# Which PSUM banks the last batch uses in the tail of the first half of a two-layer transformer kernel

## The chip, the cores and the metric

One core of a Trainium2 chip runs the whole program. Its engines are TensorE (PE; its weight loads are shown as PEld), VectorE (DVE), ScalarE (ACT), GpSimd (POOL) and SyncE (SP), which here only issues transfers. Each has a queue of its own that it works off in order, and they wait for each other by semaphores. The metric is the time of one execution on the device in microseconds (us).

## The reference

Two post-norm layers on `x` of 8 batches x 512 tokens x 256 channels, all in float32. Cut to what matters:

```python
x = layernorm(x + attn0(x))        # 16 heads of 16, causal; then a layer norm of its own with gamma, beta
x = layernorm(x + ffn0(x))         # x @ ternary(W).T * scale
x = layernorm(x + attn1(x))        # 16 query heads, 4 key heads, normalised q and k, rotary, window of 128
x = layernorm(x + ffn1(x))         # 8 heads with 8 routed experts each, top 2
```

```python
# attn1
q = q / (norm(q) + 1e-6); k = k / (norm(k) + 1e-6)
q = q * cos + rotate_half(q) * sin; k = k * cos + rotate_half(k) * sin
mask = (cols <= rows) & (cols > rows - 128)
attn = softmax(where(mask, q @ k.T / 4, -inf))
y = (attn @ v) @ Wproj.T
```

## The kernel before

The program has two halves, one after the other. `first_layers` does attn0, ffn0, attn1 and the routing gates of ffn1 for all batches; `routed_heads` does ffn1. The change is in `first_layers` alone.

**Order.** `first_layers` is a software pipeline written by hand. `places` counts places upwards, and at each place every stage is called for each batch `b` with `r = place - 64 * b`. A table of numbers says at which `r` each step is issued, so every engine's queue is fixed. Batch `b` is 64 places behind batch `b-1`, and it takes some 335 places in all; so about five batches are in work at a time, and the last one (`b = 7`) runs out with ever fewer beside it. The stages are:

- r = 0 to 80: the first attention. `maxima` makes row maxima (banks `MXB`), `scores` the scores and the weighted values (banks `STB`, `OTB`).
- r = 86 to 150: the middle. `BACK_AT` turns the attention's output back, tile by tile (L1060), VectorE divides it (L784, L786) into `o`. `TURNS_AT` turns `o`, `x1` and `x2` (L954) and ScalarE copies them to `tTm` (L614). `OUT_AT` (weights `wo`), `FFN_AT` (`tern`) and `QKV_AT` (`w1`) are products (L959), read by VectorE (L812, L832) or ScalarE (L634, L635). VectorE also takes sums of squares (L862).
- r = 157 to 228: the window attention, four tiles `t` of 128 queries, 16 places apart. Three groups of head transposes (L954 from `split`), each copied by ScalarE to `q1` or `k1` (L670); then 4 (t = 0) or 8 scores (L1119), each 128x512 in a bank of its own, ScalarE's exponential (L682), GpSimd's mask (L538, L541), and the product of weights and values for each four (L1109, bank `WVB`). ScalarE copies its result (L675), TensorE turns it back (L1125, `WVB`), VectorE divides it into `o1` (L784, L786).
- r = 232 to 261: the late part. Turns of `o1` and later of `x3` (L954, bank `WVB`, copied by L689), the projection (`wp`, L959, `MIDB`), the residual sum (L919), a layer norm (GpSimd L509 to L514, ScalarE L693), and the logits of the gates (`wsel`, L959, `MIDB`, read by L704). The gates follow on VectorE and GpSimd (`gate_part`, L68 to L112).

So in the last batch's middle its places are shared with the window attention of batches 5 and 6, and in its own window with batch 6's late part and gates.

**Banks.** PSUM has eight banks of 512 floats per partition, named in one line:

```python
MXB, STB, OTB, MIDB, SCB, WVB = (0, 1), (2, 3), 4, 5, 6, 7
```

Before TensorE writes a bank it calls `take(bank)`, which waits for the signal of the last reader of that bank, as kept in `read`:

```python
def take(bank):
    for signal, count in read.get(bank, ()):
        pe.wait_ge(signal, count)
```

All steps of the middle, of the projection and of the logits use `MIDB`. The head transposes use `SCB`. The scores use `SCB`, and `WVB` for the second and fourth (`SIDE_AT = (1, 3)`). `MXB` and `STB` are used by the first attention only, `OTB` by it and by the first projections of a batch.

Of the kernel before, what the change touches and what calls it, by code (L numbers as in the profile page):

```python
# [11 lines left out]
P = 128  # L12
# [113 lines left out]
def first_layers(nc, dram, kept):  # L126

    ctx = ExitStack()
    with ctx:
# [225 lines left out]
        def bank_of_step(k):  # L355

            return WVB if k in SIDE_AT else SCB
# [197 lines left out]
        def _(act):  # L555
# [53 lines left out]
            def middle(b, r):  # L609
                for n, at in enumerate(TURNS_AT):  # L610
                    for k in range(DK):
                        if r == at[k] + 1:
                            act.wait_ge(tr_ps, 6 * b + 2 * n + k + 1)
                            a.activation(tTm[:, k, :], ps[:, MIDB, :], ACT.Copy).then_inc(tr_sb, 1)  # L614
# [11 lines left out]
                for t, at in enumerate(QKV_AT):  # L626
                    if r == at + 1:
# [6 lines left out]
                        a.activation(qkv[:, t, :], ps[:, MIDB, 0:QKV], ACT.Copy).then_inc(qkv_ready, 1)  # L634
                        a.activation(sq[:], ps[:, MIDB, 0:QK], ACT.Square).then_inc(sq_ready, 1)  # L635
# [7 lines left out]
            def window(b, r):  # L643
                for t in range(NT):
# [19 lines left out]
                    for n, at in enumerate(T1_AT):  # L664
                        if c == at + 1:
# [4 lines left out]
                            a.activation(to, ps[:, SCB, :].rearrange("p (j q) -> p j q", q=P), ACT.Copy).then_inc(t1_a, 1)  # L670
# [6 lines left out]
                    if 0 <= k < (2 * KV if t else KV):  # L677
# [4 lines left out]
                        a.activation(p1T[:, e1 % RING1, :], ps[:, bank_of_step(k), :], ACT.Exp, scale=ATT_SCALE).then_inc(exp1_ready, 1)  # L682
# [26 lines left out]
        def _(dve):  # L709
# [90 lines left out]
            def middle(b, r):  # L800
                for t, at in enumerate(BACK_AT):
                    if r == at + 1:
                        if b:
                            dve.wait_ge(tr_ps, 6 * (b - 1) + 2)
                        normalised(0, t, NT * b + t + 1, on_ps, rden, rden_ready, MIDB, o, o_ready)
                for t in range(NT):
                    half = slice(t % 2 * D, (t % 2 + 1) * D)
                    if r == OUT_READ_AT[t]:
# [3 lines left out]
                        v.tensor_tensor(out=z[:, t, :], in0=ps[:, MIDB, half], in1=bo[:], op=ALU.add).then_inc(z_ready, 1)  # L812
# [16 lines left out]
                    if r == FFN_READ_AT[t]:  # L829
                        dve.wait_ge(ffn_ps, NT * b + (t | 1) + 1)  # L830
                        dve.wait_ge(x1_ready, NT * b + t + 1)
                        v.scalar_tensor_tensor(out=z[:, t, :], in0=ps[:, MIDB, half], scalar=tscale[:, 1:2], in1=x1[:, t, :],  # L832
# [109 lines left out]
        def _(pe):  # L942
# [48 lines left out]
            def maxima(b, r):  # L991
# [6 lines left out]
                if 0 <= r < UNITS:  # L998
# [5 lines left out]
                    if count >= 2:  # L1004
# [5 lines left out]
                       start=False, stop=True).then_inc(mx_ps, 1)  # L1010
                n = r - TURN_AT
# [42 lines left out]
            def middle(b, r):  # L1054
                for t, at in enumerate(BACK_AT):
                    if r == at:
                        pe.wait_ge(ot_ready, NG * b + NG)
                        take(MIDB)
                        for c in range(NG):
                            last = nc.tensor.transpose(ps[:, MIDB, c * P:(c + 1) * P], oTs[:, c, t * P:(t + 1) * P], ident[:])  # L1060
                        last.then_inc(on_ps, 1)
                        read[MIDB] = [(o_ready, NT * b + t + 1)]
# [826 lines left out]
```

## Time and profile before

| | us |
|---|---|
| median of three runs | 3143.86 (3143.39 to 3143.93) |
| the profiled execution | 3137.28 |
| its span on the core | 3135.6 |
| PE busy | 2941.9 (94%) |
| DVE busy | 2444.6 (78%) |
| ACT busy | 1556.6 (50%) |
| POOL busy | 1477.1 (47%) |
| granted TensorE clock, mean | 0.974 |

The last 2088 us, in which TensorE is nearly always busy, are the second half. The first half ends at about 1047 us. The profile's slices show the place where TensorE has most idle time, between about 840 and 1047 us, and where its granted clock is lowest.

### The profile page before, as it was taken

What the parts mean: (1) busy time and instruction counts of PE and PEld (TensorE: products, weight loads), DVE (VectorE), ACT (ScalarE), POOL (GpSimd) and SP (SyncE); (2) the same over time, 40 slices, a digit from 0 to 9 for tenths busy, and PEclk for the clock granted to TensorE, in tenths of its full rate; (3) what the DMA queues carried; (4) which work ended last, traced back from release to release, by engine and by line L of the source; (5) the groups of instructions that cost most, each with busy time, mean ns of one, the idle gap of its engine ahead of it and who ended that gap; (6) DMA issues with size and microseconds to landing.
All of it is one profiled execution on the core that took longest, in us unless ns stands there. A gap on an engine that the chain in (4) does not pass through costs nothing.

```text
span 3135.6 us, 47123 instructions
## 1 busy us (share of the span) xinstructions
PE 2941.9 (94%) x14690; PEld 2279.0 (73%) x14690; DVE 2444.6 (78%) x6473; ACT 1556.6 (50%) x3726; POOL 1477.1 (47%) x2111
## 2 busy tenths in 40 slices
PE   7989999999776799999999999999999999999996
PEld 4566666666443588888888888888888888888775
DVE  4566687677553598888888888888888888888886
ACT  2457666766654244444444444444444444444454
POOL 1223444444433155455555555455555555555555
PEclk8999999999987799999999999999999999999998
DMA  3222212221110311110101010110111010101111
GB/s 123 84 70 69 94 56 66 96 69 47 36 68 24 131 39 43 58 41 28 71 28 41 27 71 28 41 58 31 38 58 41 28 71 28 41 28 71 34 41 61
DMA packets 62281, 170.70 MB, mean 54 GB/s; under 512 B 12496, under 2 KB 26064, under 8 KB 51408
## 3 DMA queue, kind: packets, MB, share of 16 engines
q1 hardware_dynamic: 62032, 167.69, 15.3%
q8 instruction: 118, 1.93, 0.2%
q14 instruction: 131, 1.07, 0.1%
HBM read 131.73 MB, written 35.39 MB: 53 GB/s over the span
## 4 chain that ended last, share of the span: by engine, by line
PE 61%; DVE 4%; issue 1%; ACT 1%; POOL 1%; ACTq 0%; POOLq 0%; DVEq 0%
PE psB L1743 52%; PE psB L1826 6%; PE psB L1816 3%; DVE vacc L1606 1%; DVE pTB L1655 1%; DVE room L1606 0%; DVE vacc L1602 0%; DVE nmaxB L1649 0%; DVE statsC L1712 0%; DVE rounds L1645 0%; POOL total L1443 0%; DVE room L1602 0%; ACT pTB L1525 0%; ACT late L1556 0%; DVE late L77 0%
## 5 line engine op out<-in xcount | busy, mean ns | idle before, releaser
L1743 PE MATMUL psB<-whl,rounds 128*128 128x512 f32 x6144 | 1446.7, 391 | 6.2 <-DVE vacc L1606 3.9
L1743 PEld LDWEIGHTS psB<-whl,rounds 128*128 128x128 f32 x6144 | 1148.4, 188 | 247.8 <-DVE vacc L1606 6.7
L1506 ACT ACTIVATE room<-psB,go 128x256 f32<-128x256 f32 x1024 | 422.0, 471 | 351.3 <-PE psB L1743 347.5
L1443 POOL TENSOR_TENSOR total<-room 128x256 f32<-128x256 f32 x256 | 189.3, 739 | 782.7 <-ACT room L1506 773.0
L1606 DVE SCALAR_TENSOR_TENSOR vacc<-psB,gs,vacc 128x128 f32<-128x128 f32 x1536 | 434.9, 342 | 30.2 <-PE psB L1743 28.6
L1443 POOL TENSOR_TENSOR total<-total,room 128x256 f32<-128x256 f32 x512 | 388.2, 758 | 86.9 <-ACT room L1506 29.6
L773 DVE TENSOR_REDUCE nmx<-psA 128x1 f32<-128x128 f32 (+3 forms) x512 | 245.1, 485 | 226.8 <-PE psA L1009 224.6
L1516 ACT ACTIVATE rounds<-vsum 128x128 fp32r<-128x128 f32 x256 | 79.6, 311 | 449.9 <-DVE vsum L1641 449.9
L599 ACT ACTIVATE room<-psA 128x384 f32<-128x384 f32 (+1 forms) x384 | 197.8, 522 | 115.0 <-PE psA L1032 97.2
L1606 DVE SCALAR_TENSOR_TENSOR room<-psB,go,room 128x256 f32<-128x256 f32 x512 | 222.0, 474 | 27.8 <-PE psB L1743 27.8
L1008 PE MATMUL psA<-rounds 128*128 128x256 f32 (+2 forms) x512 | 220.6, 432 | 20.9 <-DMA rounds<-rounds 13.2
L1520 ACT ACTIVATE probsB<-psB,nmaxB 128x512 f32<-128x512 f32 x256 | 176.6, 690 | 100.8 <-DVE nmaxB L1649 100.8
L1602 DVE TENSOR_SCALAR room<-psB,go 128x256 f32<-128x256 f32 x512 | 222.3, 475 | 4.9 <-PE psB L1743 0.9
L504 POOL TENSOR_SCALAR_AFFINE_SELECT room<-room 128x256 f32<-128x256 f32 x256 | 112.5, 446 | 236.8 <-ACT room L599 236.1
L1448 POOL TENSOR_TENSOR total<-total,room 128x256 f32<-128x256 f32 x256 | 189.1, 739 | 38.4 <-DVE room L1623 1.8
L1826 PE MATMUL psB<-pTB,rounds 128*128 128x512 f32 x768 | 192.7, 400 | 11.6 <-DVE pTB L1655 11.6
L1743 PE MATMUL psB<-rounds 128*128 128x512 f32 x768 | 201.4, 397 | 0.0
L1743 PE MATMUL psB<-rounds,whl 128*128 128x512 f32 x768 | 187.0, 393 | 4.4 <-DVE whl L1575 4.4
L1602 DVE TENSOR_SCALAR vacc<-psB,gs 128x128 f32<-128x128 f32 x512 | 155.0, 344 | 38.7 <-PE psB L1743 36.4
L1649 DVE TENSOR_REDUCE nmaxB<-psB 128x1 f32<-128x512 f32 x256 | 175.1, 684 | 7.0
L1826 PEld LDWEIGHTS psB<-pTB,rounds 128*128 128x128 f32 x768 | 143.2, 190 | 50.6 <-DVE pTB L1655 15.6
L1743 PEld LDWEIGHTS psB<-rounds,whl 128*128 128x128 f32 x768 | 145.3, 189 | 36.8 <-PEq L1735 4.7
(189 smaller groups left out, 4692.7 us busy)
## 6 DMA issues: line engine op xcount, KB each, us to landing
rounds<-routed_input SPq DMA_DIRECT2D x65, 1024.0 KB, 4.8
rounds<-split_heads SPq DMA_DIRECT2D x384, 64.0 KB, 2.3
room<-in_wf SPq DMA_DIRECT2D x8, 2304.0 KB, 10.0
split_heads<-raw SPq DMA_DIRECT2D x30, 512.0 KB, 2.8
routed_input<-xhl SPq DMA_DIRECT2D x8, 1024.0 KB, 4.2
x_in<-in_x SPq DMA_DIRECT2D x8, 512.0 KB, 4.2
x<-in_x SPq DMA_DIRECT2D x8, 512.0 KB, 4.7
routed_residual<-x SPq DMA_DIRECT2D x8, 512.0 KB, 2.6
```

Source lines behind the costliest of these rows:

```text
L599: a.activation(pT[:, 2 * g % SLOTS + i, to:to + width], ps[:, bank_of_score(g, s), first:first + width], ACT.Exp).then_inc(exp_ready, 1)
L773: v.tensor_reduce(out=nmx[:, g % 2, column:column + 1], in_=ps[:, MXB[count % 2], 0:(qt + 1) * P], axis=AX.X, op=ALU.max, negate=True).the ...
L1008: mm(bank[:, 0:columns], q4[:, head, qt * P:(qt + 1) * P], k4[:, head, 0:columns], start=True, stop=False)
L1443: g.tensor_tensor(out=total[:], in0=weighted[:, 0, :] if k == 1 else total[:], in1=weighted[:, k, :], op=ALU.add).then_inc(added, 1)
L1448: g.tensor_tensor(out=total[:], in0=total[:], in1=part[:, t, 0, :], op=ALU.add).then_inc(added, 1)
L1506: a.activation(weighted[:, k, :], ps[:, RING + c % NRING, e * D:(e + 1) * D], ACT.Copy, scale=go[:, t, 2 * pair + e:2 * pair + e + 1]).the ...
L1520: a.activation(probs[:, qt % 2, :], ps[:, PROJ + qt % 2, :], ACT.Exp, bias=nmax[:, qt:qt + 1], accum_out=rowsum[:, qt:qt + 1]).then_inc(ex ...
L1602: v.tensor_scalar(out=dst, in0=src, scalar1=scale, scalar2=None, op0=ALU.mult).then_inc(gated, 1)
L1606: v.scalar_tensor_tensor(out=dst, in0=src, scalar=scale, in1=dst, op0=ALU.mult, op1=ALU.add).then_inc(gated, 1)
L1649: v.tensor_reduce(out=nmax[:, qt:qt + 1], in_=ps[:, PROJ + qt % 2, :], axis=AX.X, op=ALU.max, negate=True).then_inc(max_ready, 1)
L1743: last = mm(out, stationary(s), moving(m), start=(k == 0), stop=(k == n - 1))
L1826: last = mm(ps[:, CTX, :], vhl[:, st, kt, :], pT[:, m, kt, :], start=(k == 0), stop=(k == NT * len(TERMS) - 1))
```

## The change

For the last batch alone, three functions choose other banks than for the rest. The middle's sixteen tiles are numbered `i` (back-transposes 0 to 3, turns of `o` 4 and 5, output products 6 and 7, turns of `x1` 8 and 9, ffn products 10 and 11, turns of `x2` 12 and 13, QKV products from 14 on) and go round `MIDB`, both `MXB` and both `STB`. The window's scores go round `MXB` and `STB`, so they use neither `SCB` nor `WVB`. The second group of head transposes goes to `OTB`. TensorE also notes the last reader of `MXB` now. The readers on ScalarE and VectorE are given the same banks; nothing else of them changes. Before this, `MXB` had no entry in `read`.

```diff
-        def bank_of_step(k):
+        def bank_of_step(b, k):
 
-            return WVB if k in SIDE_AT else SCB
+            return (*MXB, *STB)[k % 4] if b == B - 1 else WVB if k in SIDE_AT else SCB
+
+        def bank_of_heads(b, n):
+
+            return OTB if b == B - 1 and n == 1 else SCB
+
+        def bank_of_middle(b, i):
+
+            return (MIDB, *MXB, *STB)[i % 5] if b == B - 1 else MIDB
...
+                    read[MXB[count % 2]] = [(max_ready, count + 1)]
...
                 for t, at in enumerate(BACK_AT):
                     if r == at:
                         pe.wait_ge(ot_ready, NG * b + NG)
-                        take(MIDB)
+                        bank = bank_of_middle(b, t)
+                        take(bank)
...
-                            take(MIDB)
-                            turn(MIDB, 0, lambda t: src[:, t, k * P:(k + 1) * P]).then_inc(tr_ps, 1)
-                            read[MIDB] = [(tr_sb, 6 * b + 2 * n + k + 1)]
+                            bank = bank_of_middle(b, 4 + 4 * n + k)
+                            take(bank)
+                            turn(bank, 0, lambda t: src[:, t, k * P:(k + 1) * P]).then_inc(tr_ps, 1)
+                            read[bank] = [(tr_sb, 6 * b + 2 * n + k + 1)]
...
+                            bank = bank_of_middle(b, 6 + 4 * n + t // 2)
                             if t % 2 == 0:
-                                take(MIDB)
+                                take(bank)
...
-                        take(MIDB)
-                        width(ps[:, MIDB, 0:QKV], tTm, w1, QKV, t).then_inc(qkv_ps, 1)
-                        read[MIDB] = [(sq_ready, NT * b + t + 1)]
+                        bank = bank_of_middle(b, 14 + t)
+                        take(bank)
+                        width(ps[:, bank, 0:QKV], tTm, w1, QKV, t).then_inc(qkv_ps, 1)
+                        read[bank] = [(sq_ready, NT * b + t + 1)]
...
-                            take(SCB)
-                            turn(SCB, 0, lambda u: split[:, HG * n + u, :].bitcast(F32)).then_inc(t1_ps, 1)
-                            read[SCB] = [(t1_a, 3 * count + n + 1)]
+                            bank = bank_of_heads(b, n)
+                            take(bank)
+                            turn(bank, 0, lambda u: split[:, HG * n + u, :].bitcast(F32)).then_inc(t1_ps, 1)
+                            read[bank] = [(t1_a, 3 * count + n + 1)]
...
-                        take(bank_of_step(k))
+                        take(bank_of_step(b, k))
...
-                        read[bank_of_step(k)] = [(exp1_ready, STEPS1 * b + FIRST1[t] + k + 1)]
+                        read[bank_of_step(b, k)] = [(exp1_ready, STEPS1 * b + FIRST1[t] + k + 1)]
```

The order of instructions is the same on all engines; what differs is for what TensorE waits. Three places show it. In each row the waits that the instruction carries stand in brackets (line numbers of the changed kernel are 9 to 15 higher).

TensorE in the last batch's middle, from the first turn of `o` to the first output product, before:

```order
L954 MATMUL psA<-ident,o 128x128 [waits o_ready]
L954 MATMUL psA<-ident,o 128x128 x3
L954 MATMUL psA<-ident,o 128x128 [waits tr_sb,o_ready]
L954 MATMUL psA<-ident,o 128x128 x3
L954 MATMUL psA<-ident,split 128x128 [waits t1_a,lo1_ready,hi1_ready]
L954 MATMUL psA<-ident,split 128x128 x3
L1125 MATMUL psA<-ident,oT1 128x128 [waits ot1_ready]
L1125 MATMUL psA<-ident,oT1 128x128 x3
L959 MATMUL psA<-wo,tTm 128x256 [waits tr_sb]
```

The same place in the changed kernel:

```order
L963 MATMUL psA<-ident,o 128x128 [waits exp_ready,o_ready]
L963 MATMUL psA<-ident,o 128x128 x3
L963 MATMUL psA<-ident,o 128x128 [waits o_ready]
L963 MATMUL psA<-ident,o 128x128 x3
L963 MATMUL psA<-ident,split 128x128 [waits t1_a,lo1_ready,hi1_ready]
L963 MATMUL psA<-ident,split 128x128 x3
L1140 MATMUL psA<-ident,oT1 128x128 [waits ot1_ready]
L1140 MATMUL psA<-ident,oT1 128x128 x3
L968 MATMUL psA<-wo,tTm 128x256 [waits o_ready,tr_sb]
```

The second turn no longer waits for ScalarE's copy of the first (`tr_sb`); the first one now waits for the first attention's last exponentials (`exp_ready`), and the output product for the division (`o_ready`) of a bank used two turns ago.

TensorE at the start of the last batch's window (tile 0), from the second group of head transposes to the first projection of batch 6, before:

```order
L954 MATMUL psA<-ident,split 128x128 [waits t1_a,lo1_ready,hi1_ready]
L954 MATMUL psA<-ident,split 128x128 x3
L1125 MATMUL psA<-ident,oT1 128x128 [waits ot1_ready]
L1125 MATMUL psA<-ident,oT1 128x128 x3
L954 MATMUL psA<-ident,split 128x128 [waits t1_a,lo1_ready,hi1_ready]
L954 MATMUL psA<-ident,split 128x128 x3
L1119 MATMUL psA<-q1,k1 128x512 [waits t1_a]
L1119 MATMUL psA<-q1,k1 128x512 [waits o1_ready]
L954 MATMUL psA<-ident,o1 128x128 [waits exp1_ready,o1_ready]
L954 MATMUL psA<-ident,o1 128x128 x3
L1119 MATMUL psA<-q1,k1 128x512 [waits exp1_ready]
L1119 MATMUL psA<-q1,k1 128x512 [waits tre_sb]
```

In the changed kernel:

```order
L963 MATMUL psA<-ident,split 128x128 [waits ot_ready,lo1_ready,hi1_ready]
L963 MATMUL psA<-ident,split 128x128 x3
L1140 MATMUL psA<-ident,oT1 128x128 [waits ot1_ready]
L1140 MATMUL psA<-ident,oT1 128x128 x3
L963 MATMUL psA<-ident,split 128x128 [waits t1_a,lo1_ready,hi1_ready]
L963 MATMUL psA<-ident,split 128x128 x3
L1134 MATMUL psA<-q1,k1 128x512 [waits sq_ready,t1_a]
L1134 MATMUL psA<-q1,k1 128x512 [waits sq_ready]
L963 MATMUL psA<-ident,o1 128x128 [waits o1_ready]
L963 MATMUL psA<-ident,o1 128x128 x3
L1134 MATMUL psA<-q1,k1 128x512 [waits tr_sb]
L1134 MATMUL psA<-q1,k1 128x512 [waits sq_ready]
```

The late turn of `o1` lost its wait for the scores' exponentials (`exp1_ready`), the scores lost theirs for exponentials and for the late turn's copy (`tre_sb`); in their place stand signals of the middle (`sq_ready`, `tr_sb`) and, for the head transposes, of the first attention (`ot_ready`).

TensorE in tile 1 of the last batch's window, from the first score to the second turn of `x3`, before:

```order
L1119 MATMUL psA<-q1,k1 128x512 [waits t1_a]
L1119 MATMUL psA<-q1,k1 128x512 [waits o1_ready]
L1119 MATMUL psA<-q1,k1 128x512 [waits exp1_ready]
L954 MATMUL psA<-ident,x3 128x128 [waits exp1_ready,x3_ready]
L954 MATMUL psA<-ident,x3 128x128 x3
L1119 MATMUL psA<-q1,k1 128x512 [waits tre_sb]
L1119 MATMUL psA<-q1,k1 128x512 [waits exp1_ready]
L954 MATMUL psA<-ident,x3 128x128 [waits exp1_ready,x3_ready]
```

In the changed kernel:

```order
L1134 MATMUL psA<-q1,k1 128x512 [waits exp1_ready,t1_a]
L1134 MATMUL psA<-q1,k1 128x512 [waits exp1_ready] x2
L963 MATMUL psA<-ident,x3 128x128 [waits o1_ready,x3_ready]
L963 MATMUL psA<-ident,x3 128x128 x3
L1134 MATMUL psA<-q1,k1 128x512 [waits exp1_ready] x2
L963 MATMUL psA<-ident,x3 128x128 [waits tre_sb,x3_ready]
```

The second turn waits for the copy of the first in place of an exponential, and the fourth score, which stood behind that copy, waits for an exponential four scores back.

## Rows read from the trace of the kernel before

**Rows 1.** Table of stretches: busy us by engine, granted clock, DMA share, GB/s.

```profile
838.00:1047.00 209.00, 138.11 (x559) 77.06 (x557) 90.80 (x235) 100.62 (x232) 70.80 (x106) 0.76 0.11 43
1047.00:3135.00 2088.00, 2047.98 (x9472) 1691.76 (x9472) 1800.65 (x4829) 934.35 (x2275) 1107.58 (x1447) 0.99 0.13 47
```

**Rows 2.** Waits of PE, 838 to 1047 us: sum, times, longest.

```profile
PE psA L1119 <- ACT p1T L682: 16.2, 20, 3.1
PE psA L954 <- ACT x L693: 12.1, 3, 5.9
```

**Rows 3.** Timeline, last batch's middle: start, us, instruction, [idle before <-releaser].

```profile
846.59 1.08 PE L1060 MATMUL psA<-ident,oTs 128*128 128x128 f32 x4 [0.71 <-DVE o L786]
...
857.16 1.06 PE L954 MATMUL psA<-ident,o 128*128 128x128 f32 x4
...
859.00 1.09 PE L954 MATMUL psA<-ident,o 128*128 128x128 f32 x4 [0.78 <-ACT tTm L614]
...
865.89 1.97 PE L959 MATMUL psA<-wo,tTm 128*128 128x256 f32 x8 [0.33 <-DVE z L812]
```

**Rows 4.** Timeline, copy of a QKV product.

```profile
923.86 0.49 ACT L634 ACTIVATE qkv<-psA 128x384 f32<-128x384 f32 x1 [1.38 <-DVE ss L862]
```

**Rows 5.** Timeline of PE, head transposes of the window's tile 0.

```profile
941.75 1.11 PE L954 MATMUL psA<-ident,split 128*128 128x128 f32 x4
943.64 1.09 PE L954 MATMUL psA<-ident,split 128*128 128x128 f32 x4 [0.78 <-ACT q L670]
944.52 1.06 PE L1125 MATMUL psA<-ident,oT 128*128 128x128 f32 x4
945.51 1.09 PE L954 MATMUL psA<-ident,split 128*128 128x128 f32 x4
947.38 1.19 PE L1119 MATMUL psA<-q,k 128*128 128x512 f32 x2 [0.78 <-ACT k L670]
```

**Rows 6.** Timeline, scores of tile 0 and late turns of batch 6.

```profile
948.18 1.09 ACT L682 ACTIVATE p1T<-psA 128x512 f32<-128x512 f32 x2 [0.95 <-PE psA L1119]
...
949.41 1.09 PE L954 MATMUL psA<-ident,o 128*128 128x128 f32 x4 [0.84 <-ACT p1T L682]
...
950.53 0.60 ACT L689 ACTIVATE tTe<-psA 128x512 f32<-128x512 f32 x1 [1.27 <-PE psA L954]
...
951.18 0.79 PE L1119 MATMUL psA<-q,k 128*128 128x512 f32 x1 [0.26 <-ACT tTe L689]
...
952.75 1.09 PE L954 MATMUL psA<-ident,o 128*128 128x128 f32 x4 [0.78 <-ACT p1T L682]
...
954.53 3.78 PE L959 MATMUL psA<-wp,tTe 128*128 128x256 f32 x8 [0.69 <-ACT tTe L689]
```

**Rows 7.** Timeline of PE, scores of tile 1 and turns of `x3`.

```profile
971.10 1.22 PE L1119 MATMUL psA<-q,k 128*128 128x512 f32 x2 [0.69 <-ACT tTe L689]
972.67 1.09 PE L954 MATMUL psA<-ident,x 128*128 128x128 f32 x4 [0.35 <-ACT p1T L682]
...
974.53 1.92 PE L1109 MATMUL psA<-p1T,v1aug 128*32 128x512 f32 x8 [0.35 <-ACT tTe L689]
```

**Rows 8.** Timeline: head transposes of tile 2; a gate operation in tile 3.

```profile
983.93 0.63 PE L954 MATMUL psA<-ident,split 128*128 128x128 f32 x4 [0.78 <-ACT q L670]
...
985.35 0.63 PE L954 MATMUL psA<-ident,split 128*128 128x128 f32 x4 [0.34 <-ACT q L670]
...
1011.80 1.26 POOL L73 TENSOR_TENSOR late<-late,rank 128x512 f32<-128x512 f32 x1
```

**Rows 9.** Timeline: the same instructions at two levels or beside other work.

```profile
985.81 1.95 PE L959 MATMUL psA<-wsel,tTe 128*128 128x128 f32 x16
...
1040.09 3.78 PE L959 MATMUL psA<-wsel,tTe 128*128 128x128 f32 x16 [0.69 <-ACT tTe L689]
...
853.74 2.44 DVE L903 TENSOR_TENSOR split<-qn,split 128x32 fp32r<-128x32 f32 x2
...
897.86 0.29 DVE L903 TENSOR_TENSOR split<-qn,split 128x32 fp32r<-128x32 f32 x2
```

More of the change, by code:

```diff
@@ L613, in middle @@
                             act.wait_ge(tr_ps, 6 * b + 2 * n + k + 1)
-                            a.activation(tTm[:, k, :], ps[:, MIDB, :], ACT.Copy).then_inc(tr_sb, 1)
+                            a.activation(tTm[:, k, :], ps[:, bank_of_middle(b, 4 + 4 * n + k), :], ACT.Copy).then_inc(tr_sb, 1)
                 for t in range(NT):
@@ L633, in middle @@
                             act.wait_ge(ss_ready, NT * b + t)
-                        a.activation(qkv[:, t, :], ps[:, MIDB, 0:QKV], ACT.Copy).then_inc(qkv_ready, 1)
-                        a.activation(sq[:], ps[:, MIDB, 0:QK], ACT.Square).then_inc(sq_ready, 1)
+                        a.activation(qkv[:, t, :], ps[:, bank_of_middle(b, 14 + t), 0:QKV], ACT.Copy).then_inc(qkv_ready, 1)
+                        a.activation(sq[:], ps[:, bank_of_middle(b, 14 + t), 0:QK], ACT.Square).then_inc(sq_ready, 1)
                 if r == NORMS_AT + 1:
@@ L811, in middle @@
                             dve.wait_ge(x2_ready, NT * (b - 1) + t + 1)
-                        v.tensor_tensor(out=z[:, t, :], in0=ps[:, MIDB, half], in1=bo[:], op=ALU.add).then_inc(z_ready, 1)
+                        v.tensor_tensor(out=z[:, t, :], in0=ps[:, bank_of_middle(b, 6 + t // 2), half], in1=bo[:], op=ALU.add).then_inc(z_ready, 1)
                     if r == OUT_READ_AT[t] + 1:
@@ L831, in middle @@
                         dve.wait_ge(x1_ready, NT * b + t + 1)
-                        v.scalar_tensor_tensor(out=z[:, t, :], in0=ps[:, MIDB, half], scalar=tscale[:, 1:2], in1=x1[:, t, :],
+                        v.scalar_tensor_tensor(out=z[:, t, :], in0=ps[:, bank_of_middle(b, 10 + t // 2), half], scalar=tscale[:, 1:2], in1=x1[:, t, :],
                                                op0=ALU.mult, op1=ALU.add).then_inc(z_ready, 1)
@@ L1057, in middle @@
                         pe.wait_ge(ot_ready, NG * b + NG)
-                        take(MIDB)
+                        bank = bank_of_middle(b, t)
+                        take(bank)
                         for c in range(NG):
-                            last = nc.tensor.transpose(ps[:, MIDB, c * P:(c + 1) * P], oTs[:, c, t * P:(t + 1) * P], ident[:])
+                            last = nc.tensor.transpose(ps[:, bank, c * P:(c + 1) * P], oTs[:, c, t * P:(t + 1) * P], ident[:])
                         last.then_inc(on_ps, 1)
-                        read[MIDB] = [(o_ready, NT * b + t + 1)]
+                        read[bank] = [(o_ready, NT * b + t + 1)]
                 sources = ((o, o_ready), (x1, x1_ready), (x2[b % 2], x2_ready))
@@ L1077, in middle @@
                                 pe.wait_ge(tern_ready, 6)
+                            bank = bank_of_middle(b, 6 + 4 * n + t // 2)
                             if t % 2 == 0:
-                                take(MIDB)
-                            width(ps[:, MIDB, t % 2 * D:(t % 2 + 1) * D], tTm, rhs, D, t).then_inc(done, 1)
-                            read[MIDB] = [(z_ready, 12 * b + z_done + t + 1)]
+                                take(bank)
+                            width(ps[:, bank, t % 2 * D:(t % 2 + 1) * D], tTm, rhs, D, t).then_inc(done, 1)
+                            read[bank] = [(z_ready, 12 * b + z_done + t + 1)]
                 for t, at in enumerate(QKV_AT):
```

8 lines of the change are left out of this document (4 added, 4 removed).

## The prediction

> **What bounds the kernel now.** I read the table of stretches first [rows 1]. From 1047 us on the second layer's experts run with TensorE busy 2048 of 2088 us at a granted clock of 0.99: nothing of the change is in there, and its length is taken as fixed. The 209 us before, from 838 to 1047 us, are the tail of the first half, in which no batch behind the last one fills the gaps: TensorE is busy 138 us at a mean clock of 0.76, ScalarE 101, VectorE 91, GpSimd 71. No engine is full, so this stretch is as long as a chain of short steps that hand over to each other, and TensorE's queue, in a fixed order, is what ties them together. The second view is TensorE's waits in that stretch [rows 2]. The largest, 16.2 us in 20 times, is a score matmul (L1119) waiting for the exponential (ACT L682); a transpose waiting for the layer norm on ScalarE (L693) has 12.1 us. Only the first kind can be a wait for a bank; the second is for data. The third view is the timeline of the tail, from which all terms below come.
>
> What matters there is which waits are for a PSUM bank still being read, and whether the engine that reads it would have been late anyway. Each term is "how much earlier does the next thing on the path start", followed along TensorE's queue. As every engine's order is fixed and no transfer is waited for in this stretch up to its end, a shift that reaches the path is carried to 1047 us.
>
> **The change part by part.** No instruction is added, removed or moved on any engine; bank numbers and TensorE's waits are all that differs, so nothing has a cost of its own.
>
> *Back-transposes and first turn of the last batch.* A back-transpose waits 0.71 us until VectorE has divided the tile before it out of the same bank [rows 3]; with another bank it follows at once and what stands behind it comes 0.7 earlier. Of the other two tiles the first one's wait is covered (behind it stands a score whose exponential ScalarE starts only after two table loads), and the last has none. **0.7.** The two turns of `o` start 1.84 us apart (857.16 and 859.00), the second after 0.78 of waiting for ScalarE's copy [rows 3]. Two groups of four transposes that don't wait for each other start 0.88 apart at this clock (943.64, 944.52 in [rows 5]). **1.84 - 0.88 = 1.0.** ScalarE's second copy keeps up, since its first is over by then. The third output product waits 0.33 for VectorE's reads of the first two [rows 3]: **0.3.** The turns of `x1` and `x2` show no bank wait; their neighbours do the waiting. **0.**
>
> *The four QKV products.* Two of them wait for ScalarE's squares. But ScalarE's next copy had itself waited 1.38 for VectorE's sum of squares of the tile before [rows 4], long after the product was there. What ends last is the ping-pong of ScalarE and VectorE, and only the fourth product, which ends just ahead of its copy, can give anything: **0.1**, between nothing and the 0.33 that the nearest wait of this kind has [rows 3].
>
> *Head transposes, window tile 0.* The three groups start at 941.75, 943.64 and 945.51 with the turn back of batch 6 between (944.52) [rows 5]. With the second group in bank OTB it starts 0.88 after the first, the turn back 0.88 later, the third group another 0.88: 2.64 for 3.76. **1.1**, and the first score, 947.38, with it.
>
> *Scores, window tile 0.* Here the change does most. Scores and the two late turns of batch 6's `o1` share bank WVB, so that from the first score to the first projection 7.15 us pass (947.38 to 954.53) though ScalarE has six pieces of some 0.55 to 0.60 to do [rows 6]. The chain is: two exponentials, late turn (waits 0.84 for them), its copy, a score that waits 0.26 for the copy, its exponential, the second late turn (waits 0.78 for that), its copy, the projection. With the scores out of WVB, counted from the first score: it ends at 0.8 and the first late turn, issued behind two scores, at 1.9; the exponentials run 0.8 to 1.9, the copy to 2.5; the second late turn needs only that copy, so 2.7 to 3.8, while ScalarE does the other two exponentials (2.5 to 3.7); second copy to 4.4; projection at 4.6. **7.15 - 4.6 = 2.5.** This is the term with the longest working; if ScalarE's two late exponentials fell ahead of the copy it would be 1.4.
>
> *Tile 1.* The same meeting, with the turns of `x3`. The fourth score waits 0.69 for ScalarE's copy, and the second turn 0.35 for the exponential behind it, starting at 972.67; the product of weights and values waits 0.35 for that turn's copy and starts at 974.53 [rows 7]. Afterwards the two scores run while the copy does, and the second turn starts when the copy is over, at 971.1 to 971.2: 1.5 earlier. ScalarE has room for two exponentials (1.1) before the turn is done. **1.4.** The first turn waits for the layer norm and gains nothing.
>
> *Tiles 2 and 3.* The head transposes wait 0.78 and 0.34 for ScalarE's copies [rows 8]; the same pair of waits stands in tile 3. Of 1.12 I take **1.0 each**. The scores gain nothing: their first five exponentials already run without a gap, and the product of weights and values waits for GpSimd's masks, made one after another. In the last tile the exponential of the eighth score could come one copy's length (0.6) earlier, but a gate operation of GpSimd, 1.26 long, stands between the seventh and the eighth mask [rows 8]. **0.**
>
> After tile 3 the projections, the norm, the last turns and the logits keep their banks. Sum: 0.7 + 1.0 + 0.3 + 0.1 + 1.1 + 2.5 + 1.4 + 1.0 + 1.0 = **9.1 us**. The profiled execution took 3137.28 us (span 3135.6), so it would take 3128.2. The median of the runs shown is 3143.86, 6.6 more than the profiled one; the steps are the same, so I predict 3143.9 - 9.1 = **3134.8 us**.
>
> **The rivals.** *The clock turns against it (slower).* The eight logit products (sixteen rows) take 1.95 us in one place and 3.78 in another [rows 9]: the levels 2.4 and 1.2 GHz. A mean of 0.76 in the tail [rows 1] says that about 0.52 of it is at the full level. The full level there stands behind transposes in close succession (983.93, 985.35 in [rows 8]), and the change closes gaps, which speaks against a fall. But stretches could land otherwise: were the full level lost in the whole tail, 0.52 x 138 = 72 us of work would take twice as long, half of it in the open (the stretch has 71 us of gaps to hide it): 3134.8 + 36 = 3171. The point from which it decides is 15.4 us lost (9.1 and the 6.3 that can be measured), about a fifth of that work. The Trainium skill (TensorE: Matmul & The Clock Gate, A second HAM failure mode: psum-queue depth-cycling) tells of a kernel that cycled through PSUM banks, idled briefly between groups and so went back and forth between clock levels; by that rule this rival is what the change would bring. It also says of double-buffering in PSUM, in the part on oscillation before, that it gave a warm kernel nothing. The trace shows the back and forth already in a kernel with single banks. Chance 0.04.
>
> *The clock turns for it.* Tile 0's first projections run at the low level (3.78 us for eight rows 256 wide [rows 6], as long as the sixteen 128 wide above); should a denser queue raise the clock there and in the masks' products beside it, 2 to 5 us more come off: 3130 to 3133. Chance 0.17.
>
> *Half of it is hidden anyway (same).* Each of my terms assumes that ScalarE, VectorE and GpSimd are free at the new time. VectorE's small subtractions (L903) take 0.29 us for two in one place and 2.44 in another, where a long GpSimd operation runs beside them [rows 9]: a shifted meeting of these two costs about 2. Two such meetings, or the term of tile 0 at 1.4 and half of the small ones covered, leave some 4.5: 3139.4, a difference below what can be measured. By the Trainium skill (SBUF — State Buffer, SBUF: two separate sides) the two engines share a pair of ports under an exclusive lock; the rows agree, 2.44 against 0.29. Chance 0.23.
>
> *It doesn't reach the end.* If something that doesn't move set the start of the second half, all would be absorbed: 3143.9. The load of the expert weights is issued when the last batch's window opens, far ahead, and the last stored tensor depends on the last turns, which do move. Chance 0.02.
>
> **How the numbers follow.** The forecast, 7 to 12 us off, has 0.54. A measurement of this kernel tells about 0.2% (6.3 us) from no change. Faster by more: 0.54 and the 0.17 of the better clock, less 0.01 = 0.70; within 0.2%: 0.23 + 0.02 and that 0.01 = 0.26; slower 0.04. The range must leave out 2 in 10: from 3130.0 (the better clock mostly in) to 3141.0 (most of the half-hidden case in).
>
> **What would show it.** In the changed kernel's profile: the stretch from the first back-transpose of the last batch to the start of the second half is 200 instead of 209 us, the rest the same within 2; the second turn of `o` starts 0.9 behind the first; the first projection after tile 0's first score comes 4.6 instead of 7.15 later; in tile 1 the second `x3` turn starts 0.9 instead of 1.57 behind the fourth score; head transposes of the last batch have one wait, not two; the wait of scores for exponentials falls from 16.2 to about 9. The prediction is wrong if products of the tail show other durations than before (clock), if the waits come back as waits for GpSimd's masks or VectorE, or if the second half is what changed.

## The result, and the profile after

The changed kernel takes 3122.81 us (median of 4 runs, 3118.07 to 3124.64) against 3143.62 of the kernel before, run beside it: 0.9938 of it, interval 0.9926 to 0.9950, or 19.5 us less by this ratio. That is the direction forecast, at twice the size and below the range. Its profiled execution took 3118.07 us, with a span of 3116.4.

The table of stretches of the changed kernel, with the same columns as [rows 1]:

```profile
838.00:1028.00 190.00, 124.57 (x555) 73.58 (x553) 89.62 (x231) 99.13 (x231) 71.38 (x106) 0.78 0.12 48
1028.00:3116.00 2088.00, 2048.38 (x9472) 1692.42 (x9472) 1804.43 (x4829) 933.88 (x2274) 1106.53 (x1445) 0.99 0.13 47
```

The second half is as long as it was. The tail, from the last batch's first back-transpose to the second half's first product, went from 839.75 to 1048.27 (208.5 us) before and from 837.63 to 1028.73 (191.1) now: 17.4 us less. The other 2 us of the two profiled executions lie ahead of the tail, in the part that the change leaves alone. Over all profiles of this study the tail starts anywhere from 837.6 to 844.7 us, so that is scatter.

The new thing in the first row is TensorE's busy time. It runs the same instructions, and they take 124.6 us where they took 138.1. With the same start and end as the tail itself the figures are 124.9 and 137.4: 12.5 of the 17.4 us have left the busy time and only 4.9 the gaps.

TensorE's waits in the tail, as in [rows 2] (sum, times, longest):

```profile
PE psA L1124 <- POOL p1T L550: 13.5, 6, 3.4
PE psA L963 <- ACT x L702: 12.9, 3, 5.9
PE psA L1134 <- ACT p1T L691: 12.6, 12, 3.1
PE psA L1124 <- POOL p1T L547: 4.0, 2, 2.3
```

Scores now wait 12.6 us for exponentials in 12 places where it was 16.2 in 20. Of the last batch's own scores one still waits, for 0.24 us, where nine had waited 5.0; all the others belong to earlier batches, which keep their two banks. Instead the products of weights and values wait longer for GpSimd's masks, 17.5 us in 8 places where it was 11.0 in 6. The prediction had both: that scores ahead of a mask gain nothing, and, among its signs of being wrong, that waits come back behind the masks. The wait for the norm is nearly as before (12.9, was 12.1).

The timeline answers to [rows 3], [rows 5] and [rows 6] as follows (start, us, instruction, idle before and releaser):

```profile
854.30 1.91 PE L963 MATMUL psA<-ident,o 128*128 128x128 f32 x8
...
857.71 1.38 PE L968 MATMUL psA<-wo,tTm 128*128 128x256 f32 x4
...
860.84 1.89 PE L968 MATMUL psA<-wo,tTm 128*128 128x256 f32 x8
...
935.70 1.66 PE L963 MATMUL psA<-ident,split 128*128 128x128 f32 x8
937.20 0.60 PE L1140 MATMUL psA<-ident,oT 128*128 128x128 f32 x4
937.63 0.60 PE L963 MATMUL psA<-ident,split 128*128 128x128 f32 x4
938.92 0.74 PE L1134 MATMUL psA<-q,k 128*128 128x512 f32 x2 [0.69 <-ACT k L679]
939.50 0.60 PE L963 MATMUL psA<-ident,o 128*128 128x128 f32 x4
939.85 0.71 PE L1134 MATMUL psA<-q,k 128*128 128x512 f32 x2
941.18 0.63 PE L963 MATMUL psA<-ident,o 128*128 128x128 f32 x4 [0.62 <-ACT tTe L698]
942.56 1.99 PE L968 MATMUL psA<-wp,tTe 128*128 128x256 f32 x8 [0.75 <-ACT tTe L698]
```

The waits that the change was to remove are gone: the two turns of `o` are one row of x8, so are the first two groups of head transposes (1.66 us for the eight, the clock rising among them), and the late turns stand among the scores with one wait left, for ScalarE's copy. But the rows are also shorter. Turns and head transposes took 1.09 to 1.11 us for four at 941 to 953 us before, and from the third group of head transposes on they take 0.60 to 0.63; the first projections took 3.78 and take 1.99. TensorE's clock is at its full level (2.4 GHz) where it was at the half (1.2 GHz).

How much earlier each place is reached, from the last batch's first back-transpose (839.75 before, 837.63 now):

| place | before | now | gained so far | of it forecast |
|---|---|---|---|---|
| first output product | 21.8 | 20.1 | 1.7 | 1.7 |
| first QKV product | 77.0 | 73.2 | 3.8 | 2.0 |
| head transposes of tile 0 | 102.0 | 98.1 | 3.9 | 2.1 |
| first score of tile 0 | 107.6 | 101.3 | 6.3 | 3.2 |
| first projection behind it | 114.8 | 104.9 | 9.9 | 5.7 |
| product of weights and values, tile 0 | 118.5 | 106.9 | 11.6 | 5.7 |
| the same, tile 1 | 134.8 | 121.2 | 13.6 | 7.1 |
| logits | 146.1 | 131.1 | 14.9 | 8.1 |
| first score of tile 3 | 163.8 | 148.6 | 15.2 | 9.1 |
| last projections' second half | 187.0 | 171.4 | 15.6 | 9.1 |
| second half's first product | 208.5 | 191.1 | 17.4 | 9.1 |

Between the last two lines of the table lie 1.8 us that no wait explains: the second half of the last projections, eight matmuls, took 3.75 us and now 1.97.

### The profile page after: what moved, and what is told of

Its sections match the earlier page's. It is cut to its first block, busy times and chain, and to the rows that moved or that the text cites. A ratio compares the mean times of both kernels' runs of the same rounds, so it can differ in the third digit from the quotient of the medians.

```text
span 3116.4 us, 47123 instructions
## 1 busy us (share of the span) xinstructions
PE 2926.9 (94%) x14690; PEld 2274.7 (73%) x14690; DVE 2449.1 (79%) x6473; ACT 1555.3 (50%) x3726; POOL 1476.1 (47%) x2111
## 3 DMA queue, kind: packets, MB, share of 16 engines
q8 instruction: 118, 1.93, 0.3%
q14 instruction: 131, 1.07, 0.1%
## 4 chain that ended last, share of the span: by engine, by line
PE 61%; DVE 4%; issue 1%; ACT 1%; POOL 1%; ACTq 0%; POOLq 0%; DVEq 0%
PE psB L1758 52%; PE psB L1841 6%; PE psB L1831 3%; DVE vacc L1621 1%; DVE pTB L1670 1%; DVE room L1621 0%; DVE vacc L1617 0%; DVE nmaxB L1664 0%; DVE statsC L1727 0%; DVE rounds L1660 0%; POOL total L1458 0%; DVE room L1617 0%; ACT pTB L1540 0%; ACT late L1571 0%; DVE late L77 0%
## 5 line engine op out<-in xcount | busy, mean ns | idle before, releaser
L1017 PE MATMUL psA<-rounds 128*128 128x256 f32 (+2 forms) x512 | 219.3, 430 | 22.1 <-DMA rounds<-rounds 13.9
L1841 PE MATMUL psB<-pTB,rounds 128*128 128x512 f32 x768 | 192.6, 400 | 11.6 <-DVE pTB L1670 11.6
L1841 PEld LDWEIGHTS psB<-pTB,rounds 128*128 128x128 f32 x768 | 143.3, 190 | 50.6 <-DVE pTB L1670 15.6
```

The source lines that it names most:

```text
L1017: mm(bank[:, 0:columns], q4[:, head, qt * P:(qt + 1) * P], k4[:, head, 0:columns], start=True, stop=False)
L1841: last = mm(ps[:, CTX, :], vhl[:, st, kt, :], pT[:, m, kt, :], start=(k == 0), stop=(k == NT * len(TERMS) - 1))
```

## The experiments

Theory A: the removed waits are worth what was forecast, some 9 us, and the other 8 come from the clock, which is granted sooner since gaps have closed. Theory B: the waits were sized too small and the clock is a bystander. The tail's length is always counted as above; 208.5 us before.

### The parts one by one

Each is the changed kernel with two of the three functions, or one, as before.

```diff
 # only_middle: scores and heads as before
-            return (*MXB, *STB)[k % 4] if b == B - 1 else WVB if k in SIDE_AT else SCB
+            return WVB if k in SIDE_AT else SCB
...
-            return OTB if b == B - 1 and n == 1 else SCB
+            return SCB
```

> Only the middle's tiles go round the banks; heads and scores keep theirs. Theory A (removed bank waits, plus a clock that is granted sooner where gaps close): from the last batch's first back-transpose to the second half's first product 208.5 us before, 191.1 in the changed kernel; here 2 us of waits and 1 to 2 of clock, so 204.5 to 206, and 3 to 4 off the whole. Theory B (my waits were sized too small and the clock is a bystander): the rows of the tail have the durations of before, and 4 to 5 come off by waits alone. Theory C (what was gained lies ahead of the tail): nothing comes off.

Measured: 0.9985 of the kernel before (0.9976 to 0.9993), some 4.7 us off; tail 205.9. The time fits both theories. By its rows 3.8 us were gained by the first QKV product, where the waits forecast 2.0, and 1.2 of that was lost again by the end of the tail.

```diff
 # only_heads: scores and middle as before
-            return (*MXB, *STB)[k % 4] if b == B - 1 else WVB if k in SIDE_AT else SCB
+            return WVB if k in SIDE_AT else SCB
...
-            return (MIDB, *MXB, *STB)[i % 5] if b == B - 1 else MIDB
+            return MIDB
```

> Only the second group of head transposes of the last batch goes to the first attention's bank. Theory A: 3 us of waits in tiles 0, 2 and 3 (1.1, 1.0, 1.0), and if the clock's rise at tile 0 hangs on the transposes standing close, the projections' 3.78 us fall to 1.99 and 2 to 5 more come off. Theory B: 3 off, and the first projections still take 3.78.

Measured: 0.9984 (0.9975 to 0.9992), 5.0 us; tail 202.7. The head transposes of tile 0 ran at the full level, yet the first projections still took 3.78 us: with the scores' gaps between, the clock had fallen again. Of the 5.8 us by which the tail is shorter, 1.8 stand at the second half of the last projections (1.97 us for 3.75), where this run removes no wait.

```diff
 # only_scores: heads and middle as before
-            return OTB if b == B - 1 and n == 1 else SCB
+            return SCB
...
-            return (MIDB, *MXB, *STB)[i % 5] if b == B - 1 else MIDB
+            return MIDB
```

> Only the scores of the last batch go round four banks. Theory A: 2.5 in tile 0 and 1.4 in tile 1 of waits, 3.9, and little or nothing by the clock, since the head transposes keep their gaps; the first projections may still take 3.78 us. Theory B: the same 3.9 or, if waits were undersized, 6, with durations unchanged.

Measured: 0.9976 (0.9966 to 0.9986), 7.5 us; tail 201.8. This run has the scores' new banks at the half level, which is the case that the prediction had worked out:

```profile
948.63 1.22 PE L1134 MATMUL psA<-q,k 128*128 128x512 f32 x2 [0.69 <-ACT k L679]
949.65 1.05 PE L963 MATMUL psA<-ident,o 128*128 128x128 f32 x4
950.36 1.20 PE L1134 MATMUL psA<-q,k 128*128 128x512 f32 x2
951.48 1.09 PE L963 MATMUL psA<-ident,o 128*128 128x128 f32 x4
953.26 3.78 PE L968 MATMUL psA<-wp,tTe 128*128 128x256 f32 x8 [0.69 <-ACT tTe L698]
```

From the first score to the first projection 4.63 us, forecast 4.6, where [rows 5, 6] have 7.15. The waits are worth 2.5 there. In the changed kernel the same instructions with the same waits need 3.64 (938.92 to 942.56), another 1.0 by the clock, and the projections behind them 1.8 less.

With 6.8 us in the tail this run gave more than the 3.9 of theory A, and more than the 6 that theory B allowed with durations unchanged. The durations did change: 1.8 us stand again at the second half of the last projections, 1.97 for 3.75, where no wait was removed.

```diff
 # no_heads: only the heads as before
-            return OTB if b == B - 1 and n == 1 else SCB
+            return SCB
```

> The changed kernel with the head transposes back in one bank. Theory A: loses 3.1 us of waits against the changed kernel, and the clock's part in tile 0 (up to 4) if the rise hangs on them: 194 to 198 us for the tail. Theory B: loses 3.1 alone, 194, with every row as long as in the changed kernel.

Measured: 0.9962 (0.9950 to 0.9974), 12 us off; tail 197.6, that is 6.5 longer than the changed kernel's, of which theory B allowed 3.1. But the expectation that the clock of tile 0 hangs on the heads was wrong:

```profile
939.04 1.12 PE L963 MATMUL psA<-ident,split 128*128 128x128 f32 x4
940.93 0.63 PE L963 MATMUL psA<-ident,split 128*128 128x128 f32 x4 [0.78 <-ACT q L679]
...
943.66 0.73 PE L1134 MATMUL psA<-q,k 128*128 128x512 f32 x2 [0.69 <-ACT k L679]
...
947.29 1.99 PE L968 MATMUL psA<-wp,tTe 128*128 128x256 f32 x8 [0.75 <-ACT tTe L698]
```

Without them the rise came anyway and the projections took 1.99. The clock was lost further on instead (the logits of batch 6 took 3.21 here, 1.95 in the changed kernel; the second half of the last projections 3.75, there 1.97).

```diff
 # no_scores: only the scores as before
-            return (*MXB, *STB)[k % 4] if b == B - 1 else WVB if k in SIDE_AT else SCB
+            return WVB if k in SIDE_AT else SCB
```

> The changed kernel with the scores back in their two banks: middle and head transposes only. By waits alone 2.1 + 3.1 = 5.2 off the kernel before. Theory A: the parts work together on the clock, so with the whole at about 20 and middle and heads alone at 4.7 and 4.7, this one is 9 to 12 off. Theory B: the sum of waits, 5 off.

Measured: 0.9971 (0.9960 to 0.9982), 9 us off, with a tail of 197.9; the projections took 3.78. The three parts alone sum to 4.7 + 5.0 + 7.5 = 17.2 us against 19.5, and middle and heads to 9.7 against 9. Within their intervals they add up; that they help each other on the clock, as the expectation had it, is not shown by the times. Each part by itself, though, gives more than its waits (2.1, 3.1 and 3.9), by the tails 2.6, 5.8 and 6.8.

### The same kernels again

> The kernel before once more, for a second profile of it. Theory A (the rest of the gain is the clock): the starts measured from the last batch's first back-transpose repeat where the clock does; the first projections of batch 6 take 3.78 again, the tail is 206 to 212. Theory D (the 3.78 was an accident of the one execution and is often 1.99): the tail is below 206 and my comparison of two profiles overstates the clock's part.

Measured: 0.9999 (0.9990 to 1.0008); tail 208.5 again, and the same levels at the places named here. From a second profile of the kernel before:

```profile
944.25 1.12 PE L954 MATMUL psA<-ident,split 128*128 128x128 f32 x4
...
957.03 3.78 PE L959 MATMUL psA<-wp,tTe 128*128 128x256 f32 x8 [0.69 <-ACT tTe L689]
```

Theory D is out: the 3.78 came again. That the levels can still differ between executions is shown further down.

> The changed kernel once more, for a second profile of it. Theory A: order, waits and their releasers repeat to 0.1 us, and what differs between the two profiles is at which places of the tail the rows stand at the full level; the tail is within 4 us of 191. Theory B: all durations repeat.

Measured: 0.9943 (0.9930 to 0.9956); tail 190.9 against 191.1. A few rows differ in level (four matmuls of an earlier projection 1.10 for 2.04), but the ones named here repeat. So two profiles of each kernel give 17.4 to 17.7 us for the tail.

### The clock by itself

Here no bank wait is removed. Matmuls that nothing reads are issued where TensorE waits anyway, into a bank that is free at that time.

```diff
+            def fill(bank, n):
+                take(bank)
+                for _ in range(n):
+                    mm(ps[:, bank, 0:3 * P], identr[:], cmask[:], start=True, stop=True)
...
+                            if (b, t, n) == (B - 2, 3, 1):
+                                fill(MXB[0], 5)
...
+                        if (b, t, k) == (B - 2, 3, 4):
+                            fill(MXB[0], 8)
```

> The kernel before with its banks, plus 13 matmuls of 128x384 that nothing reads, written to a free bank: 8 ahead of the fifth and 5 ahead of the last product of batch 6's last tile, where TensorE waits 3.1 and 1.8 us anyway. No wait is removed. Theory A (the clock is the other half of the gain): TensorE comes out of that place at the full level, the last batch's head transposes take 0.63 in place of 1.1 and the first projections 1.99 in place of 3.78, 2 to 5 us come off. Theory B (the clock is a bystander): 0 to +1 us.

Measured: 0.9993 (0.9984 to 1.0001), unclear; tail 205.6, 2.9 less. The head transposes came to the full level as theory A had it, the first projections did not (3.78, expected 1.99):

```profile
926.74 1.57 PE L956 MATMUL psA<-cmask,identr 128*128 128x384 f32 x8
...
937.39 0.66 PE L960 MATMUL psA<-ident,split 128*128 128x128 f32 x4
938.83 0.63 PE L960 MATMUL psA<-ident,split 128*128 128x128 f32 x4 [0.78 <-ACT q L670]
...
940.23 0.63 PE L960 MATMUL psA<-ident,split 128*128 128x128 f32 x4 [0.34 <-ACT q L670]
...
948.15 3.78 PE L965 MATMUL psA<-wp,tTe 128*128 128x256 f32 x8 [0.69 <-ACT tTe L689]
```

The head transposes run at the full level with the old waits: 2.84 us from the first to the third group (3.76 in [rows 5], 1.93 in the changed kernel). The late turns with their waits follow, and at 948 us the level is the half again. The interval reaches from 5 us less to nothing, so by its time the run holds with either theory; it decides nothing alone.

```diff
 # behind the last batch's scores, in the kernel before
+                            if (b, t, n) == (B - 1, 3, 1):
+                                fill(MXB[0], 8)
...
+                        if b == B - 1 and t == 3:
+                            fill(MXB[0], 2)
                         pe.wait_ge(ot1_ready, count + 1)
...
+                            if b == B - 1:
+                                fill(MXB[0], 2 if k else (3, 24)[n])
                             pe.wait_ge(ready, NT * b + NT)
...
+                        if b == B - 1 and t % 2 == 0:
+                            fill(MXB[0], 2 + t)
                         pe.wait_ge(tre_sb, 4 * b + 2)
...
+                    if b == B - 1:
+                        fill(MXB[0], 2)
                     pe.wait_ge(tre_sb, 4 * b + 4)
```

> The kernel before with its banks, and the unread matmuls behind the last scores, at the same places as in the changed kernel with them, where they took 4.7 off. No wait is removed. Theory A: last projections, turns and logits at the full level, 5 to 8 off the kernel before. Theory B: 0 to +2.

The run is written as the changed kernel with its three functions giving the banks of before. Measured: 0.9974 (0.9962 to 0.9985), 8.2 us off with not one wait removed. So the clock is no bystander: theory B is out.

```profile
1025.18 1.99 PE L974 MATMUL psA<-wp,tTe 128*128 128x256 f32 x8 [0.34 <-ACT tTe L698]
...
1028.11 1.97 PE L974 MATMUL psA<-wp,tTe 128*128 128x256 f32 x8 [0.23 <-DVE x L928]
1029.72 4.52 PE L965 MATMUL psA<-cmask,identr 128*128 128x384 f32 x24
1035.98 0.66 PE L969 MATMUL psA<-ident,x 128*128 128x128 f32 x4 [1.74 <-ACT x L702]
```

The projections are at 1.99 and 1.97 (3.78 and 3.75 before), and from the first of them to the second half it is 22.1 us for 26.2. Counted from tile 3's first product of weights and values, ahead of all unread matmuls, it is 35.8 us for 40.4, so the rows show 4.7 of the 8.2. The first eight cost 0.8 of what the others gave: they ran at the half level (2.76 us) and outlasted the wait that they stand in.

The whole tail of this profile is 205.6 us, only 3.0 less. The profiled execution was the longest of its seven (3139.14 against a median of 3132.94): its second half was 2.8 us longer than in [rows 1], and ahead of the first unread matmul it was 1.7 us behind the kernel before, having been 1.9 ahead in tile 1. Up to there the two kernels have the same instructions and the same waits. What differs is the level of some rows. In tile 0 the head transposes stood higher than in either profile of the kernel before,

```profile
946.04 0.63 PE L969 MATMUL psA<-ident,split 128*128 128x128 f32 x4 [0.78 <-ACT q L679]
```

and in tile 2 the logits stood lower (3.42 us, 1.95 there). So the level of a row can differ from one execution to another with nothing changed ahead of it, by some 2 us either way in these tails. Where the rest of the 8.2 lies in the other executions stays open.

The same edit in the changed kernel:

> The changed kernel with such unread matmuls in a free bank behind the last scores: 8 ahead of the last product of weights and values, 2 to 4 ahead of each late turn and projection, 24 ahead of the turn of the last x3, 2 ahead of the logits. All stand where TensorE waits. Theory A: last projections 1.99 and 1.97, logits 1.95 in place of 3.78, turns 0.63 in place of 1.1, and the second half begins at the full level: 5 to 9 us below the changed kernel. Theory B: no more than 1 either way, or a loss of up to 3 where a group of fillers outlasts its wait.

Measured: 3117.07 us, 0.9924 (0.9912 to 0.9936) of the kernel before, 4.7 us below the changed kernel run beside it; tail 185.9 for 190.9.

```profile
1008.36 1.99 PE L974 MATMUL psA<-wp,tTe 128*128 128x256 f32 x8 [0.34 <-ACT tTe L698]
...
1011.29 1.97 PE L974 MATMUL psA<-wp,tTe 128*128 128x256 f32 x8 [0.24 <-DVE x L928]
...
1021.90 2.05 PE L974 MATMUL psA<-wsel,tTe 128*128 128x128 f32 x16 [0.33 <-ACT tTe L698]
1030.09 1.19 PE L1774 MATMUL psB<-rounds,whl 128*128 128x512 f32 x2 [6.14 <-DVE whl L1606]
```

Both projections, both turns and the logits are now at the full level; the logits took 3.78. One part of the expectation failed: the second half does not begin at the full level (1.19 us for its first two products). And the faster logits bought nothing: from their start to the second half's first product it is 8.19 us in both kernels, as TensorE now waits 6.14 us for VectorE where it waited 4.40.

```diff
 # in the changed kernel's middle, bank OTB
+                            if (b, t, n) == (B - 2, 3, 1):
+                                fill(OTB, 5)
+                            if (b, t, n) == (B - 3, 3, 1):
+                                fill(OTB, 6)
...
+                        if (b, t, k) == (B - 2, 3, 4):
+                            fill(OTB, 8)
+                        if (b, t, k) == (B - 2, 3, 2):
+                            fill(OTB, 4)
+                        if (b, t, k) == (B - 3, 3, 3):
+                            fill(OTB, 8)
```

> The changed kernel with 31 unread matmuls in the middle: ahead of the fourth score and the last product of batch 5's last tile (8, 6), the third and fifth score and last product of batch 6's (4, 8, 5). Theory A: products there 1.07 in place of 1.93, transposes 0.6 in place of 1.1; the changed kernel already finds the full level soon after, so 2 to 4 us come off. Theory B: 0 to +2.

Measured: 0.9939 (0.9926 to 0.9952) against 0.9943 of the changed kernel beside it: no difference in time, though the one profile has a tail 3.0 us shorter (187.8). Inconclusive.

> The changed kernel with the unread matmuls of both places. Theory A: the late ones are worth 4.7 and those in the middle 1 to 3 us, and they are too far apart to meet, so 3114 to 3116 us. Theory B: what the late ones gave, 3117, or a little more.

Measured: 3115.8 us, 0.9919 (0.9906 to 0.9933). It has the lowest median of the study, 26 us below the kernel before; by the ratios it is 6 to 7.5 us below the changed kernel. Its gain over the late matmuls alone (0.9924) is within the intervals and not shown by the times; the tail is 182.2 us for 185.9. Its table of stretches:

```profile
844.50:1026.70 182.20, 130.65 (x637) 81.96 (x637) 90.19 (x232) 99.96 (x231) 70.86 (x106) 0.86 0.13 50
```

TensorE runs 80 instructions more than the changed kernel in the tail, at a mean clock of 0.86 instead of 0.78, and the tail is 9 us shorter.

## Why the prediction was wrong in size

What held, by its steps. What bounds the kernel: the second half did not move, and what was gained in the tail reached the end. *Back-transposes and first turn*: 1.7 forecast, 1.7 gained by the first output product. *QKV products*: 0.1 forecast, and from the first of them to the head transposes the gain went from 3.8 to 3.9. *Scores, tile 0*: 4.6 us forecast from score to projection, 4.63 measured where the clock stayed as before. *Tile 1*: from the first turn of `x3` to the product of weights and values 5.16 us before (969.37 to 974.53) and 3.76 now (955.03 to 958.79), 1.4 forecast and 1.4 gained. *Tile 3*: 4.71 us from the first head transpose to the first score before and 3.68 now, 1.0 forecast and 1.0 gained; and the last mask does stand behind the gate operation:

```profile
993.35 0.64 POOL L550 TENSOR_SCALAR_AFFINE_SELECT p1T<-p1T 128x512 f32<-128x512 f32 x1 [1.50 <-ACT p1T L691]
993.95 1.26 POOL L73 TENSOR_TENSOR late<-late,rank 128x512 f32<-128x512 f32 x1
995.17 0.64 POOL L550 TENSOR_SCALAR_AFFINE_SELECT p1T<-p1T 128x512 f32<-128x512 f32 x1
```

What failed is in the main one step, and it was taken without a word in the sum: every row kept its duration of before. The clock stood only among the rivals, at "2 to 5 us more" and a chance of 0.17. The tail's gain and the sum differ by 17.4 - 9.1 = 8.3 us, and the table's last two columns give it step by step: 1.8 in the middle, 1.3 up to tile 0's first score, where four transposes take 0.60 for 1.09, 1.0 in the scores and late turns, 1.8 in the first projections, 0.6 by the product of tile 1, 0.3 by the logits, 0.4 from tile 3's first score to the last projections' second half, and 1.8 in that half. Against these, 0.7 was given back between the logits and tile 3: in tile 2 a product of weights and values took 1.07 us before and 1.94 now,

```profile
974.51 1.94 PE L1124 MATMUL psA<-p1T,v1aug 128*32 128x512 f32 x8 [1.63 <-POOL p1T L547]
```

so the clock does not rise everywhere.

Not all of the 8.3 is clock. Of the 1.8 in the middle, 0.35 is a bank wait that the sum overlooked. It had put the turns of `x1` and `x2` and their neighbours at nothing, but before, an earlier batch's logits waited in `MIDB` for VectorE to read the last batch's ffn product, and started 0.79 behind the head transposes (903.00) where they now start 0.44 behind them (897.80):

```profile
903.79 2.02 PE L959 MATMUL psA<-wsel,tTe 128*128 128x128 f32 x16 [0.18 <-DVE z L832]
```

```profile
898.24 1.95 PE L968 MATMUL psA<-wsel,tTe 128*128 128x128 f32 x16
```

That leaves about 8 us. The steps where the waits alone account for the gain (tile 0 with the clock as before, tile 1, tile 3), the rows that are shorter with the same instructions, and the 8.2 us that unread matmuls alone gave, tie these 8 us to the clock. The amount itself is a subtraction: no run held the clock fixed with all the waits removed. The fault in the working of the rival that the clock turns for the change was to price one stretch, tile 0's projections and what stands beside them. The tail had a mean clock of 0.76 and 138 us of TensorE work, much of it at the half level and on the path, and a gap closed anywhere in it could bring the level up for the rows behind it. The argument stood in the prediction already, turned the other way, where it priced the loss of the full level at 36 us. (A slip there, without effect on the forecast: if half of the longer work is hidden, 15.4 us lost in the open takes not a fifth but some two fifths of the 72 us.)

The rival that the clock turns against the change did not come: cycling through more banks closed gaps here, and TensorE's busy time fell by 12.5 us. The clock does go back and forth still: transposes take 0.60 us for four at 984.94 and 1.08 at 998.60 in the changed kernel. The Trainium skill (TensorE: Matmul & The Clock Gate, A second HAM failure mode: psum-queue depth-cycling) tells of a kernel that cycled through banks, went back and forth between the levels and lost throughput by it. That loss did not repeat here: the same instructions went from 137.4 to 124.9 us.

The rival of half being hidden did not come either: VectorE's subtractions met GpSimd's long operations in the same places as before. The wait of scores for exponentials fell to 12.6 and not to the 9 named. What is left is no wait for data, as a score does not read an exponential: it is the bank wait of earlier batches' scores, 11.3 us before and 12.4 now, with one of 3.1 us behind ScalarE's two table loads. The change gives free banks to the last batch alone. That miss had no part in the sum; whether banks for those scores would shorten the tail was not tried.

## What to carry to other kernels

In a stretch that is a chain of short steps with TensorE in it, a removed wait can pay twice: once as the wait, and again as the clock of what stands behind it. The level can also be lost again further on, as in tile 2 here. Work out the sum at both levels of every TensorE row on the path that now runs at the half level, and let the range reach from one to the other. Where a gap can't be closed, unread matmuls into a free bank while TensorE waits anyway can buy the same: they gave 8.2 us in the kernel before and 4.7 in the changed one, with 49 such matmuls in either.

## What was not expected of the hardware

- The clock's levels mostly repeat from one execution to the next in such a tail (208.52 and 208.49 us before, 191.1 and 190.9 now), although whole runs of the same kernel spread over 10 us. They need not: with the same instructions and waits a third profile was 1.9 us ahead of the first in tile 1 and 1.7 behind it in tile 3. So some 2 us between the tails of two single profiles can be chance.
- Short TensorE work that does nothing held the level over waits here: 24 matmuls of 128x384 took 4.52 us, and the turns behind them take 0.66 in place of 1.11. In the middle of the kernel before, 13 such matmuls kept the rows at the full level up to 943 us, some 12 us longer than without them; the rows behind stood at the half again.
- With its tiles spread over more banks, TensorE's busy time for the same instructions fell from 137.4 to 124.9 us. A fall of busy time is no sign of less work.
